# The way to the first attention scores rebuilt in a four-layer graph network kernel

**Profile.** The page is one execution under the profiler, slowest core; times in us unless marked ns, Lnnn a source line. Parts: engine busy times, 40 slices in busy tenths (PEclk is TensorE's granted clock), DMA queues, the critical chain, the costliest instruction groups (busy, mean ns, idle before and its releaser), DMA issues.

```text
span 578.0 us, 13202 instructions; the slowest of 8 cores (571.0 to 578.0 us)
## 1 busy us (share of the span) xinstructions
PE 556.1 (96%) x5116; PEld 464.9 (80%) x5116; DVE 428.0 (74%) x899; ACT 382.1 (66%) x800; POOL 227.2 (39%) x185
## 2 busy tenths in 40 slices
PE   6969999999999999999999999999999999999995
PEld 5847888888874999988898778888887489899885
DVE  4679999999959676563377999999996867546175
ACT  3569999999967544040356999999996764201152
POOL 0546545554045245000372944545504624501042
PEclk8989999999999999999999999999999999999999
DMA  6678211301240000000577312130222000000002
GB/s 194 147 197 264 59 72 39 95 7 70 75 146 2 1 2 1 1 1 0 117 188 247 116 45 87 28 103 2 75 74 75 0 1 2 1 1 1 1 1 74
DMA packets 20306, 37.73 MB, mean 65 GB/s; under 512 B 4432, under 2 KB 11344, under 8 KB 20240
## 3 DMA queue, kind: packets, MB, share of 16 engines
q1 hardware_dynamic: 20240, 36.85, 22.2%
HBM read 24.39 MB, written 2.10 MB: 46 GB/s over the span
## 4 chain that ended last, share of the span: by engine, by line
PE 87%; ACT 5%; DVE 4%; issue 2%; DMA 1%; POOL 0%; DVEq 0%; SPq 0%; POOLq 0%; ACTq 0%
PE psum L1568 19%; PE psum L1441 12%; PE psum L1442 12%; PE psum L1443 12%; PE psum L1497 10%; PE psum L1549 10%; PE psum L1605 2%; PE psum L1630 2%; PE psum L1646 2%; PE psum L1465 2%; ACT row L828 2%; PE psum L1511 2%; PE psum L1555 1%; ACT xn L887 1%; DMA xT<-in_x_turned_dram 1%
## 5 line engine op out<-in xcount | busy, mean ns | idle before, releaser
L1144 DVE CUSTOM_DVE_ANT_0 row<-psum,adj_sided,we_neg 128x1024 f32<-128x1024 f32 x120 | 153.1, 1276 | 2.8 <-PE psum L1497 1.7
L828 ACT ACTIVATE row<-row,neg_max 128x1024 f32<-128x1024 f32 x128 | 147.0, 1148 | 5.6 <-DVE neg_max L1144 4.5
L1568 PE MATMUL psum<-ident,row 128*128 128x128 f32 x1024 | 136.2, 276 | 2.3 <-ACT pT L852 1.0
L1568 PEld LDWEIGHTS psum<-ident,row 128*128 128x128 f32 x1024 | 114.3, 141 | 22.0 <-ACT row L828 7.5
L1497 PE MATMUL psum<-ks,qs 96*128 96x512 f32 x256 | 91.3, 438 | 4.3 <-issue 3.2
L680 POOL TENSOR_SCALAR adj_sided<-adj_n 128x1024 f32<-128x1024 f32 x15 | 54.6, 3642 | 99.4 <-DVE neg_max L1144 75.3
L852 ACT ACTIVATE pT<-psum 128x512 f32<-128x512 f32 x144 | 83.0, 589 | 1.2 <-PE psum L1568 0.9
L1184 DVE COPY pT<-psum 128x512 f32<-128x512 f32 x112 | 77.0, 687 | 8.2 <-PE psum L1568 7.2
L1441 PE MATMUL psum<-z_lo,adjT_hi 128*128 128x256 f32 x256 | 74.4, 291 | 0.0
L633 POOL TENSOR_TENSOR rstd<-var_e,nhalf 128x4 f32<-128x4 f32 (+2 forms) x26 | 27.1, 1046 | 120.1 <-DVE minus_mean L1110 73.2
L1443 PE MATMUL psum<-z_hi,adjT_lo 128*128 128x256 f32 x256 | 72.4, 283 | 0.0
(11 more groups left out here) (173 smaller groups left out, 992.7 us busy)
## 6 DMA issues: line engine op xcount, KB each, us to landing
adjT_raw<-in_adj_turned_dram SPq DMA_DIRECT2D x8, 1024.0 KB, 5.2
adj_n<-in_adj_dram SPq DMA_DIRECT2D x7, 1024.0 KB, 7.7
ks<-k_hi SPq DMA_DIRECT2D x27, 128.0 KB, 2.6
qs<-q_hi SPq DMA_DIRECT2D x52, 64.0 KB, 2.4
x<-in_x_dram SPq DMA_DIRECT2D x2, 1024.0 KB, 5.3
ks<-k_lo SPq DMA_DIRECT2D x13, 128.0 KB, 2.7
qs<-q_lo SPq DMA_DIRECT2D x26, 64.0 KB, 2.4
out_dram<-y_out SPq DMA_DIRECT2D x3, 512.0 KB, 5.9
```

The source lines that it names most:

```text
L828: nc.scalar.activation(row[:, u % ROW_SLOTS, :], row[:, u % ROW_SLOTS, :], ACT.Exp, scale=-1.0, bias=neg_max[:, u:u + 1], accum_out=row_su ...
L1144: nc.vector.tensor_tensor_reduce(row[:, n % ROW_SLOTS, :], score_pair(n), tile, we_neg[:, h:h + 1], 3e38, ALU.add, ALU.min, neg_max[:, n:n ...
L1568: last = nc.tensor.transpose(pT_bank(k)[:, i * P:(i + 1) * P], row[:, u % ROW_SLOTS, j * P:(j + 1) * P], ident)
```

**Timings so far.**

| what | before |
| --- | --- |
| median of 3 runs (lowest to highest) | 578.31 us (577.75 to 579.08) |
| profiled execution, span of the slowest core (core 5) | 578.0 us |
| spans of the eight cores | 571.0 to 578.0 us |
| PE busy | 556.1 us, 96% |
| DVE busy | 428.0 us, 74% |
| ACT busy | 382.1 us, 66% |
| POOL busy | 227.2 us, 39% |
| matmuls of the first scores start (core 5) | 32.51 us |

**Task.**

```python
# layer 0, for each graph; x is 1024 x 256, adj 1024 x 1024, eight heads of 32
q, k, v = h @ W_q.T, h @ W_k.T, h @ W_v.T            # split in heads
scores = q @ k.T / sqrt(32) + adj * W_e[head]         # one per head
scores = where(adj != 0, scores, -inf)
attn = softmax(scores)
x = layernorm(x + (attn @ v) @ W_o.T)
...
# layers 1 to 3: three graph convolutions over the same adj, each with a residual and a layernorm
```

**Patch.** The eight signs are summed into one word, which DVE loads once and takes apart in registers. The weights of K are loaded before x, and x's first half comes in two transfers. PE projects K's first half, then makes 16 transposes, then K's second half; it projects only Q's first half, and one quarter of V, before the scores. ACT and DVE share the copies of Q's first half; K goes to `ks` by DMA alone, in slots, each with a semaphore of its own, and each of the first four units waits for its slot only. Q's second half and the other quarters of V are projected between the first four units, which all come ahead of the first transposes. K's parts lie in another place, and the second pair of adjacency tiles and the weights of later layers are loaded after K's stacking.

```diff
-    WARM_UP = 28
+    WARM_UP = 24
+    KEEP_WARM = 16
...
+        FIRST_BANK = {0: 0, 2: 2, 1: 6, 3: 7}
...
+        def stack_k_first(queue, half, r):
+
+            for part, src in enumerate((k0_hi, k0_lo, k0_hi)):
+                queue.dma_start(ks[HD * part:HD * (part + 1), half, CT * r:CT * (r + 1), :].bitcast(F32),
+                                src[HD * r:HD * (r + 1), half, :, :].bitcast(F32)).then_inc(k_first[r], 16)
...
@@ sync: loads and K's stacking @@
-            sp.dma_start(xT[:, :, 0:HALF], xT_t[0][:, :, 0:HALF]).then_inc(xT_first_in, 16)
             load_projection(wk_raw, W_kT, wk_in)
+            for c in range(CT):
+                sp.dma_start(xT[:, c, 0:HALF], xT_t[0][:, c, 0:HALF]).then_inc(xT_first_in[c], 16)
...
+            sp.wait_ge(qk_hi.sem, qk_hi.at(0, CT))
+            sp.wait_ge(qk_lo.sem, qk_lo.at(0, CT))
+            for r in range(G - 1):
+                stack_k_first(sp, 0, r)
+            sp.wait_ge(qk_hi.sem, qk_hi.at(0, CT * NH))
+            sp.wait_ge(qk_lo.sem, qk_lo.at(0, CT * NH))
+            for r in range(G - 1):
+                stack_k_first(sp, 1, r)
             for half in range(NH):
-
-                sp.wait_ge(qk_hi.sem, qk_hi.at(0, CT * (half + 1)))
-                sp.wait_ge(qk_lo.sem, qk_lo.at(0, CT * (half + 1)))
-                stack_k(sp, 0, k0_hi, k0_lo, half)
+                stack_k_first(sp, half, G - 1)
+            for r in range(G):
+
+                sp.wait_ge(k_first[r], NH * TERMS * 16)
+            load_adj(0, 0, 1)
             load_weights()
@@ scalar @@
+                    if n == 1 and not v_late(b):
+                        first_q_hi(2)
+                        first_q_hi(3)
...
-            first_x_hi(0)
             act.wait_ge(wk_in, 16)
             nc.scalar.activation(wk_hi, wk_raw, ACT.Copy).then_inc(wqk_hi_done, 1)
+            first_x_hi(0)
+            first_k_hi(0)
+            first_k_hi(1)
             first_x_hi(1)
             act.wait_ge(wq_in, 16)
             nc.scalar.activation(wq_hi, wq_raw, ACT.Copy).then_inc(wqk_hi_done, 1)
...
+            first_k_hi(2)
+            first_k_hi(3)
             act.wait_ge(q_scaled, G)
...
-            for r, part in K_BY_ACT:
-                src = (k0_hi, k0_lo, k0_hi)[part]
-                nc.scalar.activation(ks[HD * part:HD * (part + 1), NH - 1, CT * r:CT * (r + 1), :],
-                                     src[HD * r:HD * (r + 1), NH - 1, :, :].bitcast(F32), ACT.Copy).then_inc(k_copied, 1)
+            first_q_hi(0)
+            first_q_hi(1)
+
+            act.wait_ge(qk_hi.sem, qk_hi.at(0, len(FIRST_K) + CT))
+            for r in range(G):
+                for part in range(2):
+                    nc.scalar.activation(qs[0][HD * part:HD * (part + 1), 0, CT * r:CT * (r + 1), :],
+                                         q_hi[0][HD * r:HD * (r + 1), 0, :, :].bitcast(F32), ACT.Copy).then_inc(q_copied, 1)
+            project_v(0, 0)
@@ vector @@
-            first_x_lo(0)
             dve.wait_ge(wqk_hi_done, 1)
             nc.vector.tensor_tensor(wk_lo, wk_raw, wk_hi.bitcast(F32), ALU.subtract).then_inc(wqk_lo_done, 1)
+            first_x_lo(0)
+            dve.wait_ge(we_in, 16)
...
+            nc.vector.tensor_tensor(we_below, we_below, we_place, ALU.mult).then_inc(we_steps, 1)
...
+            nc.vector.reduce_sum(we_bits, we_below, AX.X).then_inc(bits_done, 1)
...
+            nc.vector.tensor_copy(side, we_bits).then_inc(bits_done, 1)
...
+            sides = nc.vector.value_load(side[0:1, 0:1], min_val=0, max_val=2 ** H - 1)
+            we_side.extend(nc.vector.snap((sides >> h) & 1) for h in range(H))
+            first_k_lo(0)
+            first_k_lo(1)
             first_x_lo(1)
...
+            first_k_lo(2)
+            first_k_lo(3)
+            first_q_lo(0)
+            first_q_lo(1)
             for r in range(G):
...
+                nc.vector.tensor_copy(qs[0][HD * 2:HD * 3, 0, CT * r:CT * (r + 1), :],
+                                      q_lo[0][HD * r:HD * (r + 1), 0, :, :].bitcast(F32)).then_inc(q_lo_copied, 1)
@@ tensor @@
-                    if b == 0 and n == 0:
-                        pe.wait_ge(q_copied, TERMS * G)
+                    if b == 0 and n < G:
+
+                        pe.wait_ge(k_first[n], NH * TERMS * 16)
+                        pe.wait_ge(q_copied, 2 * (n + 1))
+                        pe.wait_ge(q_lo_copied, n + 1)
...
-                first = NP if v_late(b) else LAG
+                first = NP
                 for n in range(first):
                     unit_scores(n)
                     if v_late(b):
                         project_v(b, n)
                     elif n == 0:
-                        project_v(b, NP - 1)
+                        project_v(b, 1)
+                    elif n == 1:
+                        project(0, FIRST_Q[2], wq_hi, wq_lo, dst=FIRST_BANK[FIRST_Q[2]])
+                        project(0, FIRST_Q[3], wq_hi, wq_lo, dst=FIRST_BANK[FIRST_Q[3]])
+                    else:
+
+                        pe.wait_ge(qk_lo.sem, qk_lo.at(0, len(FIRST_K) + n + 1))
+                        project_v(b, n)
...
+            pe.wait_ge(wqk_lo_done, 1)
             for i, k in enumerate(FIRST_K):
-
-                pe.wait_ge(xT_first_lo, CT * (k % 2 + 1))
-                if i == 0:
-                    pe.wait_ge(wqk_lo_done, 1)
-                project(0, k, wk_hi, wk_lo)
+                if i == CT:
+                    for _ in range(KEEP_WARM):
+                        nc.tensor.transpose(bank[7][:, 0:P], ident, ident)
+                project(0, k, wk_hi, wk_lo, first=i % CT == 0)
             pe.wait_ge(wqk_lo_done, 2)
-            for k in FIRST_Q:
+            for k in FIRST_Q[:CT]:
                 project(0, k, wq_hi, wq_lo)
...
-            for i in range(NP - 1):
-                project_v(0, i)
-
-            pe.wait_ge(qk_lo.sem, qk_lo.at(0, 8))
+            project_v(0, 0)
+
+            pe.wait_ge(qk_lo.sem, qk_lo.at(0, len(FIRST_K) + CT))
```

More of the change, by code:

```diff
@@ L139, in gnn_stack_kernel @@
         q_scale = sb("q_scale", [P, CT])
-        side = sb("side", [P, H], I32)
+        side = sb("side", [P, 1], I32)
         one_eps = sb("one_eps", [P, 1])
@@ L210, in gnn_stack_kernel @@
         oT = at("oT", m + 60 * KB, [P, CT, N], F32)
-        k0_hi = at("k0_hi", m + 52 * KB, [P, NH, CT, HALF], F32R)
-        k0_lo = at("k0_lo", m + 60 * KB, [P, NH, CT, HALF], F32R)
+        k0_hi = at("k0_hi", region[1] + 8 * KB, [P, NH, CT, HALF], F32R)
+        k0_lo = at("k0_lo", region[1] + 16 * KB, [P, NH, CT, HALF], F32R)
         res = at("res", m + 16 * KB, [P, NT, D], F32)
@@ L222, in gnn_stack_kernel @@
         hT_lo = at("hT_lo", m + 16 * KB, [P, CT, N], F32R)
-        we_ge, we_sign, we_abs, we_floor, we_safe, we_inv, we_below = [at(f"we_step{i}", m + 8 * KB + 64 * i, [P, H], F32)
-                                                                       for i in range(7)]
+        we_ge, we_sign, we_abs, we_floor, we_safe, we_inv, we_below, we_place = [
+            at(f"we_step{i}", m + 8 * KB + 64 * i, [P, H], F32) for i in range(8)]
+        we_bits = at("we_bits", m + 8 * KB + 64 * 8, [P, 1], F32)
         wk_raw = at("wk_raw", m + 10 * KB, [P, CT, D], F32)
@@ L248, in gnn_stack_kernel @@
         ADJT_AT = ((), (6,), (7,), (8, 9), (10, 11), (12, 13), (14,), (15,))
-        K_BY_ACT = tuple((r, part) for r in (2, 3) for part in range(TERMS))
-        K_BY_DVE = ((1, 0), (1, 1))
         Q_COPIED = (2, 3)
@@ L322, in gnn_stack_kernel @@
         eps_in = sem("eps_in")
-        xT_first_in = sem("xT_first_in")
+        xT_first_in = [sem(f"xT_first_in{c}") for c in range(CT)]
         adj_first_in = sem("adj_first_in")
@@ L334, in gnn_stack_kernel @@
         ident_zero = sem("ident_zero")
+        places = sem("places")
+        bits_done = sem("bits_done")
         ident_done = sem("ident_done")
@@ L341, in gnn_stack_kernel @@
         q_stacked = [tally("q_stacked0", 3 * STACK // 2, base=-STACK // 2), tally("q_stacked1", 2 * STACK)]
-        k_stacked = tally("k_stacked", NH * STACK, base=-len(K_BY_ACT + K_BY_DVE) * 16)
+        k_stacked = tally("k_stacked", NH * STACK, base=-NH * STACK)
+        k_first = [sem(f"k_first{r}") for r in range(G)]
         out_stored = tally("out_stored", 32, base=32)
@@ L471, in over_pair @@
             return v[:, :].unsqueeze(1).to_broadcast([P, 2, D])
-        k_copied = sem("k_copied")
         q_copied = sem("q_copied")
+        q_lo_copied = sem("q_lo_copied")
         q_copied_next = tally("q_copied_next", TERMS * len(Q_COPIED), base=-TERMS * len(Q_COPIED))
@@ L481, in stack_k @@
                 for part, src in enumerate((hi, lo, hi)):
-                    if b == 0 and half == NH - 1 and (r, part) in K_BY_ACT + K_BY_DVE:
-                        continue
                     queue.dma_start(ks[HD * part:HD * (part + 1), half, CT * r:CT * (r + 1), :].bitcast(F32),
```

(124 more changed lines are left out.)

**Effect.** Change in run time: -0.41%.

The changed kernel takes 575.75 us (median of 7 runs), the kernel before 578.31 us; the ratio is 0.9959 with a 95% interval of 0.9949 to 0.9969, which is 2.4 us (1.8 to 2.9). Forecast were 573.0 us and a gain of 5.3.

A forecast was written before the change was run, and what follows sets the result against it. The prediction took waits through PE and DVE to bound the start and ScalarE to be the limit from about 42 us; a fifth exponential 5.7 us earlier, with about 1 us clock risk, gave 578.3 - 5 = 573.3; predicted 573.0, range 570.0 to 576.6.

The forecast's parts named there:

- 5.7 us at the start: Start of the first batch: ScalarE's fifth exponential, at 44.16 us before, was to come near 38.5, 5.7 us earlier.
- about 1 us for a low clock: First scores: sparse PE work among them may keep the clock low (0.50 at 10 to 15 us), costing about 1 us.
- once units flow nothing is added, so the gain stays to the end: After the start: steady flow, limited by ScalarE, gets no added work, so the time was to be 578.3 - 5 = 573.3 us.
- the stretch from the fourth unit to the fifth exponential: From K near 33 us: DVE's maximum (1.3), copies, a V projection and ten transposes' PE work, fifth exponential near 38.5.
- 33 us for the fourth unit's K: K's stacking at the start: the fourth unit's K was to land near 33 us, before the first transposes.
- The first scores: First batch: Q's 12 matmuls end near 21.7 us; scaling (0.7) and two copies put first scores near 25, before 32.51.
- K's single queue of DMAs: Start: all of K goes through one queue, 24 issues of about 0.65 us, from near 15 to near 30.5 us.
- The forecast's way to a slower kernel: Start: late K pieces and slow-clock Q put the fourth unit at 42 us or later, about 580 us; slower 0.05.

**Why the forecast of 573.0 us was too fast.**

The forecast was a gain of 5.3 us, measured were 2.4. The forecast's own terms, 5.7 us at the start less about 1 us for a low clock, give 4.7 us; it took 5 and then 5.3.

**The main cause of the measured outcome** is that on the slowest core the flow of units starts 4.25 us earlier (ScalarE's fifth exponential at 39.91 us, before 44.16), and that about 2 us of this are lost again where the first graph passes into the second. With the second graph's adjacency loads issued behind Q's stacking the changed kernel took 0.9925 of the kernel before, in place of 0.9959; the same turn in the kernel before gave 1.0004. With the loads so placed in both, the change is worth 0.0079, 4.6 us (about 3.1 to 6.0 when the two intervals are combined).

**The step that failed** is "once units flow nothing is added, so the gain stays to the end". It holds within the first graph: 24 transposes added behind the fourth unit (2.8 us) moved the middle core's fifth exponential and its 64th by 2.9 us each. The time rose by only 1.3 us. It fails at the passage, from the 64th exponential to the 65th, which took at most 150.7 us on any core before, up to 152.7 after, and 149.9 on all cores with the loads behind Q's stacking. The change left the passage's instructions as they were. These intervals come from one execution of each kernel, and they vary: without the 16 transposes of the start one core took 153.1 us, and with the 24 added ones none took over 151.0. PE waited there up to 1.9 us for the stacking of Q, and on two cores the clock then fell to its lower level for a time (0.83 as a mean over 300 to 310 us), so that on the slowest core a wait of 1.7 us cost 2.8 us. The same core lost another 0.9 us within the second graph's attention (125.6 us from the 65th exponential to the 128th, 124.7 on the cores without a wait); cores of the kernel before that had waited lost about as much there (126.1 against 125.2).

Two things met on the cores that waited. K's stacking of the second graph landed late, so that Q's stacking began 140.8 to 141.2 us behind the 64th exponential, on the cores without a wait 138.3 to 138.7. And the piece of Q for which PE waits took 3.3 to 4.1 us to land, with the adjacency loads issued right behind it; on the slowest core a landing in 2.0 us would have been in time, at 301.9 us for a PE that was ready at 302.2. With the loads behind Q's stacking the piece landed in 2.0 to 2.2 us, and two cores whose stacking began as late waited 0.5 us at most.

The Trainium skill, "DMA: Bandwidth & Descriptors", section "Two DMAs through the same engine are not ordered", says that within one queue of one DMA engine descriptors start in order but are pipelined, so that when a later one completes an earlier one may still be writing. The landings of 3.3 to 4.1 us agree with it, but on the other four cores, whose loads followed as closely, the same piece took 2.0 us: the loads behind are not the whole of it.

Why the changed kernel meets this more than the kernel before isn't shown, nor why K's stacking lands late on some cores. A neighbouring core's loads may do it as well as the core's own; its cores reach the passage closer together (64th exponentials within 2.9 us, before 4.1). In the kernel before with the loads behind Q's stacking two cores still waited 1.2 and 1.3 us: their piece landed in 2.0 us, but their stacking had begun only 141.6 us behind the 64th exponential.

**The term that was mis-sized** is the stretch from the fourth unit to the fifth exponential. Forecast were 33 us for the fourth unit's K and 38.5 for the exponential. K landed at 33.4 as forecast, the exponential came at 39.91. A V quarter took 1.9 us on PE and sixteen transposes 1.9 us, and the fifth unit's scores stand behind both; the forecast had put some 5.5 us for the whole stretch, and it took 6.5. So the start gained 4.25 us where 5.7 were forecast before the 1 us set aside for the clock.

**What was right.** The first scores were forecast near 25 us and came at 25.15. That they are not what counts, but the fourth unit behind K's single queue of DMAs, holds: with all of Q projected ahead of the scores the middle core's first exponential came 3.1 us later, the fifth 0.6 us, and the ratio stayed at 0.9956. The forecast's way to a slower kernel, a fourth unit at 42 us or later, did not come: it was at 33.41 us. The low clock feared among the scores did not come on the slowest core: 1.00 in both stretches between 24 and 46 us, where before it was 0.87 from 32.5 to 46. On core 1 it was 0.84 from 24 to 32.5 us.

**What was left out of the sum:** the 16 transposes between K's halves. Without them the kernel took 0.9984 of the kernel before, so they are worth 1.4 us of the 2.4 (0.5 to 2.4 when the two intervals are combined). PE then idles 2.0 us on the slowest core, the granted clock is 0.72 at 18 to 24 us and seven matmuls of K start 0.43 us apart in place of 0.23. The Trainium skill, "TensorE: Matmul & The Clock Gate", section "What's actually happening", says that the throttled state is the default and activity releases it; the traces agree, with 1.00 in this stretch when the transposes stand in the gap.

**What to carry to other kernels.**

A gain at the start need not reach the end: here a meeting of transfers some 260 us behind it took about 2 us back. Compare the interval between two far marks on every core, not only the start: here 149.9 us was the value of cores without a wait, and cores above it showed at once where the time went. Judge a start by the first instruction of the steady flow, not by the first product. Where the slowest core counts, filling a short gap of TensorE ahead of dense work can be worth more than work moved: here 1.4 us, and nothing measurable for the placing of Q's second half.

**What the runs showed of the hardware.**

- The slowest core changes from one execution to the next. In the profiled execution of the changed kernel and the five further ones that count it was core 7, 5, 6, 0, 6 and 2 (in the last, core 7 tied at 573.9 us), with 573.6 to 574.4 us, while the fastest core took 567.8 to 568.6 us. The slowest core had a mean granted clock of 0.992 to 0.994, the fastest one of 0.997 to 1.000.
- A stream of 128x512 matmuls changed between TensorE's two levels within the projection of K: on core 5 of the kernel before its starts lay 0.43 us apart and, from 15.9 us on, 0.23; on core 2 without the 16 transposes 0.23 and, from 18.18 us on, 0.43.
- Stacking K by 24 DMAs from one queue took from 15.77 us to the landing at about 33.4 us on the slowest core. Single issues took 0.57 to 0.60 us, but one pair took 2.01 us (at 26.32 us) in place of the usual 1.20. Everything behind it in the queue was issued 0.8 us later.
- One 64 KB transfer within the core, with three loads of 1 MB issued 0.05 us behind the end of its own issue, landed in 2.0 us on four cores and in 3.3 to 4.1 us on the other four; with the loads issued later it landed in 2.0 to 2.2 us on all eight.
